# Edge layer of a graph network: a new sequence of work, merged products, and a dot product summed by GpSimd

**Trace summary.** The page is one execution under the profiler, slowest core; times in us unless marked ns, Lnnn a source line. Parts: engine busy times, 40 slices in busy tenths (PEclk is TensorE's granted clock), DMA queues, the critical chain, the costliest instruction groups (busy, mean ns, idle before and its releaser), DMA issues. The chain is left out here.

```text
span 6381.8 us, 134058 instructions
## 1 busy us (share of the span) xinstructions
PE 4374.8 (69%) x29794; PEld 3474.2 (54%) x29794; DVE 4933.3 (77%) x13214; ACT 2474.8 (39%) x7406; POOL 3983.7 (62%) x4166
## 2 busy tenths in 40 slices
PE   3244433433334326888888888888888888888887
PEld 2122222222222225777777777777777777777776
DVE  3355665556555567999999999999999999999995
ACT  1000000000000003555555555556555555555553
POOL 4777777777777505666666666666666666666661
PEclk9866666666666667999999999999999999999997
DMA  4222222222222227777777777777777777777772
GB/s 103 45 61 58 58 61 61 60 58 59 61 61 57 45 44 166 155 150 156 151 152 154 151 155 153 149 155 152 154 153 151 154 152 153 154 151 156 153 151 59
DMA packets 629211, 739.18 MB, mean 116 GB/s; under 512 B 383641, under 2 KB 526745, under 8 KB 626809
## 3 DMA queue, kind: packets, MB, share of 16 engines
q0 software_dynamic: 166400, 384.48, 34.4%
q1 hardware_dynamic: 462376, 350.91, 19.6%
HBM read 313.61 MB, written 94.20 MB: 64 GB/s over the span
## 5 line engine op out<-in xcount | busy, mean ns | idle before, releaser
L975 POOL DMA_INDIRECT source<-table,idx_b x1664 | 1687.5, 1014 | 692.6 <-issue 476.3
L458 POOL DMA_INDIRECT rows<-table,idx_c x1664 | 1617.9, 972 | 573.3 <-issue 506.9
L1066 PE MATMUL p_suma<-prod,ident 128*128 128x192 f32 x6656 | 1300.5, 354 | 21.3 <-DMA prod<-prod 20.8
L1081 PE MATMUL p_sumb<-prodb,ident 128*128 128x192 f32 x6656 | 1241.1, 329 | 99.2 <-DVE prodb L1283 99.1
L1066 PEld LDWEIGHTS p_suma<-prod,ident 128*128 128x128 f32 x6656 | 1212.6, 209 | 85.1 <-DMA prod<-prod 55.6
L1081 PEld LDWEIGHTS p_sumb<-prodb,ident 128*128 128x128 f32 x6656 | 1111.5, 190 | 241.1 <-DVE prodb L1283 96.3
L1044 PE MATMUL p_w<-w_part,hid 96*128 96x512 bf16 (+1 forms) x3328 | 973.5, 358 | 340.7 <-DVE prodb L1360 219.2
L528 PE MATMUL win<-hot,rows 128*35 128x128 f32 x3328 | 652.3, 376 | 753.1 <-DVE hot L764 731.6
L528 PEld LDWEIGHTS win<-hot,rows 128*35 128x35 f32 x3328 | 501.8, 159 | 974.7 <-issue 616.5
L1305 DVE TENSOR_TENSOR prod<-p_w,v 128x384 f32<-128x384 f32 x1664 | 841.3, 547 | 0.0
L776 DVE TENSOR_TENSOR acc<-acc,win 35x128 f32 x1664 | 465.5, 280 | 468.2 <-issue 255.4
(11 more groups left out here) (173 smaller groups left out, 4677.5 us busy)
## 6 DMA issues: line engine op xcount, KB each, us to landing
prod<-prod POOLq DMA_DIRECT2D x416, 768.0 KB, 6.2
dst_row<-local_d SPq DMA_DIRECT2D x208, 512.0 KB, 6.0
hid<-hid_d SPq DMA_DIRECT2D x208, 384.0 KB
hid_d<-high SPq DMA_DIRECT2D x312, 128.0 KB
nodes<-parts_d SPq DMA_DIRECT2D x1664, 24.0 KB
rows<-table,idx_c POOLq DMA_INDIRECT x1664, 2.5
hid_d<-middle SPq DMA_DIRECT2D x208, 128.0 KB
source<-table,idx_b POOLq DMA_INDIRECT x1664
```

Of the source, the lines that this page charges most:

```text
L458: pool.indirect_dma_start(rows[:, s, t], None, table, bass.IndirectOffsetOnAxis(ap=idx_c[:, s, t:t + 1], axis=0)).then_inc(rows_landed[s][ ...
L975: pool.indirect_dma_start(source[:, b, t], None, table1, bass.IndirectOffsetOnAxis(ap=idx_b[:, b, t:t + 1], axis=0)).then_inc(source_lande ...
L1066: mm = pe.matmul(p_suma[:, h * HT * OA:(h + 1) * HT * OA], ident[:], prod[:, h, u], start=(u == 0), stop=(u == 7))
L1081: mm = pe.matmul(p_sumb[:, h * HT * OB:(h + 1) * HT * OB], ident[:], prodb[:, h, :, u, 0:OB], start=(u == 0), stop=(u == 7))
```

**Starting point.**

| | us |
|---|---|
| time, median of 3 runs | 6378.81 (6377.78 to 6379.17) |
| the profiled execution's own time | 6383.62 |
| its span | 6381.8 |
| VectorE busy in the span | 4933.3 (77%) |
| TensorE (matmul) busy | 4374.8 (69%) |
| GpSimd busy | 3983.7 (62%) |
| ScalarE busy | 2474.8 (39%) |

**Reference program.**

```python
r = edge_vec / norm(edge_vec);  sh1 = SQRT3 * r                     # (E, 3)
xs, xd = x[edge_src], x[edge_dst]
s1 = concat([xs[:, :8], xd[:, :8]])                                 # (E, 16)
v1 = concat([xs[:, 8:].reshape(E, 8, 3), xd[:, 8:].reshape(E, 8, 3)])  # (E, 16, 3)
w  = relu(emb @ fc1_w1 / sqrt(10)) @ fc1_w2 / sqrt(16)              # 512: Wss, Wvv, Wsv, Wvs, each (16, 8)
vdot1 = einsum('euk,ek->eu', v1, sh1) / SQRT3
s_t = a1 * (s1 . Wss + vdot1 . Wvv)                                 # (E, 8)
v_t = a1 * ((s1 . Wsv)[:, :, None] * sh1[:, None, :] + v1 . Wvs)    # (E, 8, 3)
w2 = relu(emb @ fc2_w1 / sqrt(10)) @ fc2_w2 / sqrt(16)              # 384: Ass, Avv, Bss, Bvv, Csv, Cvs, each (8, 8)
vdot2 = einsum('euk,ek->eu', v_t, sh1) / SQRT3
scal  = a2 * (s_t . Ass + vdot2 . Avv);  gates = a2 * (s_t . Bss + vdot2 . Bvv)
vecs  = a2 * ((s_t . Csv)[:, :, None] * sh1[:, None, :] + v_t . Cvs)
edge_out = concat([tanh(scal), vecs * tanh(gates)[:, :, None]]) * norm[:, None]
return segment_sum(edge_out, edge_dst)
```

**Modification.** The features of the two ends are laid out so that one VectorE instruction can do what two or more did: `s1` holds each scalar channel twice and, as a third number, the dot product of the vector channel with the edge's direction; `v1` has the three components innermost. The weights of even and odd tiles lie in PSUM in mirrored orders, so that those of two tiles meet in one stretch, and the weight table has 1,600 columns in place of 896. The dot product is summed by two additions on GpSimd (in `along`), and VectorE's reduction (`vdot_sum`) goes. In the second layer the product with the vectors is one instruction for two tiles in place of two. On TensorE, the sums of the second layer run half 0 first and one batch later relative to the loop, those of the first layer are split, and both windows are written to separate columns of `p_win`. On ScalarE, `split` comes ahead of the tanh; on GpSimd, `along` comes ahead of `weigh`; on VectorE, the messages come later in the batch.

```diff
@@ -829,28 +829,30 @@
-        s1 = sb("s1", [P, 2, T, 16])
-        v1 = sb("v1", [P, 2, T, 3, 16])
-        vr = sb("vr", [P, T, 3, 16])
-        vdot = sb("vdot", [P, 2, T, 16])
+        s1 = sb("s1", [P, 2, T, 16, 3])
+        v1 = sb("v1", [P, 2, T, 16, 3])
+        vr = sb("vr", [P, T, 16, 3])
+        vr_two = sb("vr_two", [P, T, 16])
-        vt = sb("vt", [P, T, 3, 8])
+        vt = sb("vt", [P, T, 8, 3])
+        vt_along = sb("vt_along", [P, T, 8, 3])
...
@@ -989,17 +991,19 @@
                 if has(lo, -2):
-                    gather(kn, bn, i + 2, ahead, range(0, 3))
+                    gather(kn, bn, i + 2, ahead, range(0, 2))
                 if has(lo, 0):
                     halve_a(i, lo, 0)
                 if has(lo, -2):
-                    gather(kn, bn, i + 2, ahead, range(3, 5))
+                    gather(kn, bn, i + 2, ahead, range(2, 4))
+                if has(lo, 0):
+                    halve_a(i, lo, 1)
+                if has(lo, -2):
+                    gather(kn, bn, i + 2, ahead, range(4, 5))
+                if has(lo, -1):
+                    along((b + 1) % RING, i + 1, None if lo is None else lo + 1)
                 if has(lo, 2):
                     weigh(b, i - 2, lo)
-                if has(lo, 0):
-                    halve_a(i, lo, 1)
-                if has(lo, -1):
-                    along((b + 1) % RING, i + 1, None if lo is None else lo + 1)
...
@@ -1020,9 +1024,18 @@
                     pool.wait_ge(vdot_done, i)
+                if past(lo, 2):
+
+                    pool.wait_ge(w_used, a_end(i - 2, None if lo is None else lo - 2))
                 pool.nop(nofuse=True)
-                pool.tensor_tensor(vr[:], v1[:, b % 2], direction(i).unsqueeze(3).to_broadcast([P, T, 3, 16]), ALU.mult
+                pool.tensor_tensor(vr[:], v1[:, b % 2], direction(i).unsqueeze(2).to_broadcast([P, T, 16, 3]), ALU.mult
                                    ).then_inc(vr_made, 1)
+                pool.wait_ge(vr_made, 2 * i + 1)
+                pool.nop(nofuse=True)
+                pool.tensor_tensor(vr_two[:], vr[:, :, :, 0], vr[:, :, :, 1], ALU.add).then_inc(vr_made, 1)
+                pool.wait_ge(vr_made, 2 * i + 2)
+                pool.nop(nofuse=True)
+                pool.tensor_tensor(s1[:, b % 2, :, :, 2], vr_two[:], vr[:, :, :, 2], ALU.add).then_inc(vdot_done, 1)
...
@@ -1040,9 +1053,10 @@
                     pe.wait_ge(w_used, n - 3)
-                cols = slice(512, 896) if net else slice(0, 512)
-                pe.matmul(p_w[t // 2 % 2][:, t % 2, 0:cols.stop - cols.start], hid[:, (b - net) % RING, t // HT, net, t % HT * P:(t % HT + 1) * P],
-                          w_part[:, cols], start=True, stop=True).then_inc(w_mm, 1)
+                first, wide, to = ((0, 512, 0), (384, 512, 512), (WB, 384, 128), (WB + 320, 384, 512))[2 * net + t % 2]
+                to += t // 2 % 2 * 1024
+                pe.matmul(p_ws[:, to:to + wide], hid[:, (b - net) % RING, t // HT, net, t % HT * P:(t % HT + 1) * P],
+                          w_part[:, first:first + wide], start=True, stop=True).then_inc(w_mm, 1)
...
@@ -1070,13 +1084,13 @@
                 def sum_b(h, us):
-                    if not has(lo, 1 + h):
+                    if not has(lo, 2):
                         return
                     if us[0] == 0:
-                        pe.wait_ge(joined_b, 2 * i - 1 - h)
-                        if past(lo, 2) and h == 0:
-
-                            pe.wait_ge(sumb_read, 2 * (i - 1))
+                        pe.wait_ge(joined_b, 2 * (i - 2) + 1 + h)
+                        if past(lo, 3) and h == 0:
+
+                            pe.wait_ge(sumb_read, 2 * (i - 2))
...
@@ -1104,23 +1118,24 @@
                 weights(4, 5, net=0)
-                sum_b(1, range(0, 4))
+                sum_b(0, range(0, 4))
                 weights(6, 7, net=0)
-                sum_b(1, range(4, 8))
+                sum_b(0, range(4, 8))
                 weights(0, 1, net=1)
                 if has(lo, -1):
                     destinations(k + (b + 1) // RING, (b + 1) % RING, i + 1, None if lo is None else lo + 1)
                 weights(2, 3, net=1)
+                sum_b(1, range(0, 4))
+                weights(4, 5, net=1)
+                sum_b(1, range(4, 8))
                 windows(0)
-                weights(4, 5, net=1)
-                sum_a(0, range(0, 8))
+                windows(1)
                 weights(6, 7, net=1)
-                windows(1)
-                sum_b(0, range(0, 4))
+                sum_a(0, range(0, 4))
                 if has(lo, -1):
                     for t in range(2):
                         tile_weights(k + (b + 1) // RING, (b + 1) % RING, i + 1, None if lo is None else lo + 1, t, 0)
-                sum_b(0, range(4, 8))
+                sum_a(0, range(4, 8))
...
@@ -1150,9 +1165,9 @@
                 for j, end in enumerate((source[:, b], dst_v)):
-                    act.activation(s1[:, b % 2, :, 8 * j:8 * j + 8], end[:, :, 0:8], ACT.Copy).then_inc(ends_split, 1)
-                    act.activation(v1[:, b % 2, :, :, 8 * j:8 * j + 8],
-                                   end[:, :, 8:F].rearrange("p t (u k) -> p t k u", k=3), ACT.Copy
+                    act.activation(s1[:, b % 2, :, 8 * j:8 * j + 8, 0:2], end[:, :, 0:8].unsqueeze(3).to_broadcast([P, T, 8, 2]),
+                                   ACT.Copy).then_inc(ends_split, 1)
+                    act.activation(v1[:, b % 2, :, 8 * j:8 * j + 8].rearrange("p t u k -> p t (u k)"), end[:, :, 8:F], ACT.Copy
...
@@ -1193,6 +1208,12 @@
                         min_val=0, max_val=ACC - P)
+                if has(lo, -1):
+                    split(k + (b + 1) // RING, (b + 1) % RING, i + 1, None if lo is None else lo + 1)
+                if has(lo, -1):
+
+                    act.wait_ge(ends_split, 4 * (i + 2))
+                    act.sem_inc(ends_read, 1)
...
@@ -1202,12 +1223,6 @@
                     act.activation(cv[:, b % 2], sumb_v[:, :, 16:48], ACT.Copy).then_inc(sumb_read, 1)
-                if has(lo, -1):
-                    split(k + (b + 1) // RING, (b + 1) % RING, i + 1, None if lo is None else lo + 1)
-                if has(lo, -1):
-
-                    act.wait_ge(ends_split, 4 * (i + 2))
-                    act.sem_inc(ends_read, 1)
...
@@ -1268,15 +1283,6 @@
             dve.wait_ge(vec_landed, 16)
-            def vdot_sum(b, i, lo):
-
-                dve.wait_ge(vr_made, i + 1)
-                if past(lo, 2):
-
-                    dve.wait_ge(w_used, a_end(i - 2, None if lo is None else lo - 2))
-                dve.tensor_reduce(vdot[:, b % 2], vr[:].rearrange("p t k u -> p t u k"), AX_X, ALU.add
-                                  ).then_inc(vdot_done, 1)
-
...
@@ -1295,17 +1301,16 @@
                 dve.wait_ge(w_mm, a_tiles(i, lo) + t + 2)
-                dve.tensor_tensor(o[:, :, :, 0:16], pw[:, :, 0:256].rearrange("p t (u o) -> p t u o", u=16),
-                                  s1[:, r, t:t + 2].unsqueeze(3).to_broadcast([P, 2, 16, 16]), ALU.mult)
+                dve.tensor_tensor(o[:, :, :, 24:48],
+                                  pw[:, 384:640].rearrange("p (u o) -> p u o", o=8).unsqueeze(2).to_broadcast([P, 32, 3, 8]),
+                                  v1[:, r, t:t + 2].rearrange("p t u k -> p (t u k)").unsqueeze(2).to_broadcast([P, 96, 8]),
+                                  ALU.mult)
                 if t == 0:
                     dve.wait_ge(vdot_done, i + 1)
-                dve.tensor_tensor(o[:, :, :, 16:24], pw[:, :, 256:384].rearrange("p t (u o) -> p t u o", u=16),
-                                  vdot[:, r, t:t + 2].unsqueeze(3).to_broadcast([P, 2, 16, 8]), ALU.mult)
-                for j in range(2):
-                    dve.tensor_tensor(o[:, j, :, 24:48].rearrange("p u (k o) -> p u k o", k=3),
-                                      pw[:, j, 384:512].rearrange("p (u o) -> p u o", u=16).unsqueeze(2).to_broadcast([P, 16, 3, 8]),
-                                      v1[:, r, t + j].rearrange("p k u -> p u k").unsqueeze(3).to_broadcast([P, 16, 3, 8]),
-                                      ALU.mult).then_inc(w_used, 1)
+                dve.tensor_tensor(o[:, :, :, 0:24],
+                                  pw[:, 0:1280].rearrange("p (t o) -> p t o", t=2)[:, :, 0:384],
+                                  s1[:, r, t:t + 2].rearrange("p t u c -> p (t u c)").unsqueeze(2).to_broadcast([P, 96, 8]),
+                                  ALU.mult).then_inc(w_used, 2)
...
@@ -1350,17 +1355,16 @@
                 dve.wait_ge(w_mm, b_tiles(it, lo) + t + 2)
-                dve.tensor_tensor(q[:, :, :, 0:24], pw[:, :, 0:192].rearrange("p t (u o) -> p t u o", u=8),
+                dve.tensor_tensor(q[:, :, :, 0:24], pw[:, 256:896].rearrange("p (t o) -> p t o", t=2)[:, :, 0:192].rearrange("p t (u o) -> p t u o", u=8),
                                   in_b[:, t:t + 2, 0:8].unsqueeze(3).to_broadcast([P, 2, 8, 24]), ALU.mult)
```

(83 more changed lines are left out.)

**Predicted.** The prediction took VectorE to bound the edge layer. Savings on its path and waits of 2.07 us a batch, times 208, gave 430 us, less a few us for larger weights: 5950 us, range 5850 to 6090.

**Outcome.** The kernel now needs 4.9% less time.

The kernel after takes 6064.39 us (median of 4 runs, 6063.64 to 6066.03) against 6378.99 us before: a ratio of 0.9507, 95% interval 0.9491 to 0.9524. That is 314.6 us less. The prediction was 5950 us, range 5850 to 6090.

A forecast was written before the change was run, and what follows sets the result against it.

The forecast's parts named there:

- the kernel is bound by VectorE: Edge layer: VectorE, busy 138.0 of 150 us, was taken to set the batch time of 18.52 us.
- 1.55 us of VectorE's path per batch: Edge layer, VectorE: 12 fewer product instructions save 1.05 us a batch, and the sum over vr leaving saves 0.5 us.
- a third to a half of VectorE's 1.4 us of waits a batch would go: Edge layer: the new TensorE order starts half-sums earlier, removing perhaps that share of VectorE's waits for suma and cv.
- TensorE, at 89% busy, becomes the next limit and stops the gain: Edge layer: TensorE keeps its work and stops the gain short of VectorE's floor of 15.6 us a batch.
- the 16.45 us forecast: Edge layer: the expected time of one batch after the change, against 18.52 us before.
- two additions of about 0.4 us each fit on GpSimd: GpSimd: two added additions of 128 elements and two waits on itself fit into its 3.7 us wait a batch for cv.
- The feared way to end slower, a late dot product: GpSimd's dot product arrives behind its gathers and each batch's first product waits; above 2 us a batch eats the gain.
- The 6475 us named for a delay of 2.5 us a batch: Kernel time predicted if the late dot product from GpSimd held up each batch by 2.5 us; chance of slower 0.05.
- 430 us were forecast: Whole kernel: 2.07 us saved a batch times 208 batches, less a few us for larger weights at the start.

**Why the prediction was right in its direction and wrong in its mechanism.**

**The main cause of the measured gain is the new sequence, not VectorE's shorter work.** With the sequence of before and all the rest of the change (merged products, new layouts, GpSimd's dot product), the kernel took 6381.4 us, no gain at all. With the new sequence, the new layouts and GpSimd's dot product, and the products cut back into as many instructions as before (twelve more a batch), it took 6158.2 us: 220 of the 315 us. The merged products added 94 us on top of the new sequence, and GpSimd's dot product some 8 us, hardly to be told from nothing (6072.3 us with the reduction back on VectorE). The parts don't add up as independent terms; the sequence is what lets the others count.

**The failed step: "the kernel is bound by VectorE", read from a busy time of 138 of 150 us.** With merged products in the old sequence VectorE's busy time fell from 459 to 437 of 500 us, its waits grew by 0.7 us a batch, and the time stayed. The traces fit a loop through three engines, once a batch: 6.5 us on VectorE from the copied first-layer sum to the first product pair of the second layer, 11.4 us on TensorE from there through three half-sums in program order, and 0.6 us for the copy to reach VectorE. Such legs add up to the batch in any kernel; what makes them look like the limit here is that TensorE is busy in 10.9 of the 11.5 us of its leg (from 3000 to 3500 us) and that both engines enter their legs from a wait for the other. VectorE's other instructions ran while TensorE went through its leg, and made VectorE look nearly full. In the new sequence TensorE's leg took 10.2 us, with about 11 matmuls of the second layer's sums in it in place of 16, and the batch 17.07 us. Part of the shorter leg goes with a higher granted clock, 0.99 in place of 0.94. Which of the moves on TensorE, ScalarE and GpSimd was needed was not taken apart, and no run holds the clock still, so the loop is read from the traces and not shown by an experiment of its own.

The Trainium skill, Perfetto Trace Analysis, section Identifying the Most-Contended Engine, says to take the engine with the highest occupancy as the bottleneck and to work on it first. By that rule VectorE was the engine to relieve; here the measurement decides otherwise: relieving it alone gave a ratio of 1.0004.

**"1.55 us of VectorE's path per batch": the size was nearly right, the path was not there.** VectorE's busy time fell from 17.00 to 15.65 us a batch, 1.35 us, and to 16.17 us with the merged products in the old sequence. In the old sequence only 0.33 us lay on VectorE's leg of the loop, and TensorE's leg grew by 0.39 us, 0.26 us of it because one merged product frees two tiles' weights at its end where two products had freed the first one earlier. This was read from the traces; no run isolates it. The Trainium skill, Perfetto Trace Analysis, section Optimizing Scalar/DVE Operations, says that where an engine that isn't saturated causes bubbles on others, breaking its instructions up may let work be completed sooner; the trace agrees, with TensorE's start 0.21 us before the pair's end with two products and 0.05 us after it with one.

**That a third to a half of VectorE's 1.4 us of waits a batch would go: this term failed.** By the prediction's own sum it is most of the distance from 5950 to 6064 us: 0.5 us a batch was forecast, 0.02 us came. VectorE's waits were 1.37 us a batch for the first layer's sum and the second layer's copy, and 1.35 us after, at other places: 0.97 us of it in the mean for a second-layer sum that still read the half of the product buffer to be overwritten. With that sum moved one place earlier on TensorE, the kernel took 5914.7 us, 150 us less. The Trainium skill, Perfetto Trace Analysis, section Optimization Strategy, says that a gap that repeats on the engine that should be saturated can mean too few buffers; the trace agrees with a buffer as the cause (0.72 us in most batches), and an earlier reader was enough, without another buffer.

**That TensorE, at 89% busy, becomes the next limit and stops the gain: wrong.** With the second layer's half-1 sum moved one place earlier on TensorE it did the same matmuls in a batch of 16.31 us, shorter than the 16.45 us forecast, and VectorE was busy 487 of 500 us.

**That two additions of about 0.4 us each fit on GpSimd: right**, with 0.41 and 0.56 us; GpSimd's wait of 3.7 us for the copied sum had room for them. The feared way to end slower, a late dot product, was not seen: 7.3 us of waiting on it in the whole kernel. (The 6475 us named for a delay of 2.5 us a batch adds up to about 6470.)

That the time lay inside the range was luck: 430 us were forecast, three quarters of it from VectorE's shorter work, and 315 us were measured, for which that work alone, in the old sequence, gave nothing.

**What to carry to other kernels.**

Before an engine at 90% is taken for the limit, follow one round of dependences, from one product through the engines to the next of its kind. The legs of a round add up to the period in any case; look at what each leg waits for. If the engines wait only for one another at the ends of their legs, work on a leg is what counts, and an engine can be busy nine tenths of the time while less work off its leg is worth nothing, as here. After a reordering, look for the wait that opened in place of the closed one, above all a buffer that is overwritten before its last reader, and look at when a merged instruction releases what its parts released one by one.

**What the runs showed of the hardware that was not expected.**

Taking TensorE work away made the kernel slower in one of two places. With half of the second layer's half-1 sum left out of the kernel before, 1.35 us of matmuls a batch, TensorE waited 1.12 us a batch in place of 0.37 for VectorE's last products of the first layer, its granted clock over 3000 to 3500 us was 0.85 against 0.97 before, and the first layer's half-0 sum behind these waits ran at the lower level (0.50 in the window read) and took 4.55 us in place of 3.16 us; the kernel lost 166 us. With half of the half-0 sum left out the clock fell to 0.89 and that sum took 4.20 us, but the kernel won 63 us. That the clock is the whole cause of the loss was not shown. In the kernel after with the half-1 sum moved one place earlier, where TensorE was busy 467 of 500 us, the clock was 1.00. The Trainium skill, TensorE: Matmul & The Clock Gate, Part 1, says that the throttled clock is the default and that activity releases it; the runs agree in their direction.

In the kernel after, the batches are not alike: in fours, which is one turn of the loop, their mean distances are 16.43, 18.03, 17.39 and 16.45 us, where before they are within 18.41 to 18.64 us. Once in four batches ScalarE starts its copy to `suma` only after some 2.9 us of "issue" (111.9 us, 39 times in 158 batches); in the turn read VectorE waits 1.65 us for it, and TensorE's next half-sum of the second layer then takes 2.77 us in place of 1.47. That ScalarE's loop turn starts this was not tested.
